# A graph kernel's edge stage: two packed gathers of active source rows per chunk, spread by one-hot products, and source sums taken over 256 edges

## Chip, cores and metric

The kernel runs on one core of a Trainium2 chip. The metric is the device time of one execution in microseconds (us); the median of three runs counts.

## The reference

There are 100,000 nodes with rows x of 32 values and 50,000 edges, sorted by dst. Cut to what matters:

```python
# L0: three rounds of means over incoming edges, then a layer norm
final = x / 4
for _ in range(3):
    x_k = segment_sum(x_k[src], dst) / max(indegree, 1)
    final = final + x_k / 4
y = layernorm(x + final)
# L1: two edge MLPs, summed by dst and by src, then a node MLP
fwd = mlp([y[dst], y[src], edge_attr], W1f, b1f, W2f, b2f)   # relu(relu(. W1 + b1) W2 + b2)
bwd = mlp([y[src], y[dst], edge_attr], W1b, b1b, W2b, b2b)
flow = concat([segment_sum(fwd, dst), segment_sum(bwd, src)])
out = layernorm(y + mlp(flow, W1n, b1n, W2n, b2n))
```

A node without incoming edges has zero means from the first round on, so its y is the layer norm of 1.25 x. A source node that has incoming edges is called active here.

## The kernel before

Edges lie in 98 chunks of 512 (`NCH`, `CE`), four tiles of 128 to a chunk (`U`). Node sums stay on chip in `node_sums`. The front part runs these stages after each other:

- Set-up (to 146 us of the span): ids, window places and degrees. From 31 us on GpSimd gathers `x[src]` into `ring`, four DMAs a chunk (L398); the ring holds 49 chunks.
- Lookups (146 to 285 us): for each edge, whether its source is active. SyncE loads two chunks' lanes at a time (`src_rows`, L862, two buffers, waiting on `off_ready`). ScalarE makes one-hots of them (L918, L922), TensorE looks the bits up (L798), VectorE takes them out (L608, L613). VectorE then numbers the active edges of a chunk (`slot`), and these are packed into two tiles of 128 (`CW`): the list `get_c`.
- Layer 0 (384 to 650 us): VectorE weighs the gathered rows (`products`, L691), TensorE sums them by dst (L828), VectorE adds them to `node_sums` (L709); SyncE stores the means in 49 groups (L870). Chunks 49 to 97 are gathered as the ring comes free.
- Layers 1 and 2 (654 to 1317 us): the same with two gathers a chunk from the means, by `get_c` (L415). Beside layer 2 the y rows are normed (`centre`, `spread_of`, `finish`, L717 to L741) and stored as `means[2]`, named `y_rows`.

The edge stage `edges_fast` (1317 to 2611 us) has one queue per engine, each looping over the chunks, tied by counting semaphores. `body(c)` of each engine does:

- TensorE (L1785): `flow_products(c-1)` (L1764, L1768), four transposes of `feat` (L1794, semaphore `turned`), the hidden product (L1798), `flow_sums(c-1)` (L1778, and the window sums L1480), `y_at_dst(c+1)` (L1754).
- ScalarE (L1837): places y at dst, casts `y_hi(c+1)`, copies `feat_t` after `turned`, casts `y_mid(c+1)`, `split(c-1)`, the hidden layer, `take_sums(c-1)`.
- VectorE (L1703): `add_windows(c-2)` with four one-hots (L1488, L1471), `y_split_rest(c+1)` (L1637), `flows(c-1)` (L1673), `same(c)` (L1714), `y_split_lo(c+1)` (L1642), `split_rest(c-1)` (L1679), picks (L1633), `split_lo(c-1)` (L1684), picks, `stage_get(c+2)` (L1628), `targets(c-1)` (L1693 to L1701, semaphore `put_ready`).
- GpSimd (L1570), body s: four gathers of y at src into `feat` (L1580) for chunk s, each followed by one of the four scatters (L1587) of chunk s-3, which add the backward sums to `backward[u % 2]`. A scatter waits for the one before it on its table to land. The body waits ahead of both for `put_ready` and `sums_ready` of chunk s-3, which VectorE and ScalarE give in their bodies s-2; TensorE needs the gathered rows in its body s.
- SyncE loads places, windows, ids and edge attributes.

`nodes_out` then runs the node MLP (2611 to 2910 us).

## Time and profile before

| | us |
|---|---|
| median of 3 runs | 2916.74 (2916.51 to 2919.14) |
| profiled execution | 2911.6 |
| its span | 2909.9 |
| TensorE busy in the span | 1705.7 (59%) |
| VectorE busy | 1898.5 (65%) |
| ScalarE busy | 1162.4 (40%) |
| GpSimd busy | 1974.7 (68%) |

GpSimd's busy time here is the issuing of indirect DMAs. The mean granted clock of TensorE is 0.67 of full speed. Shares of the span are means over stages with different limits, so the rows below are read by stage. The profile lies 5.1 us under the median.

### The profile page before, as it was taken

What the parts mean: (1) busy time and instruction counts of PE and PEld (TensorE: products, weight loads), DVE (VectorE), ACT (ScalarE), POOL (GpSimd) and SP (SyncE); (2) the same over time, 40 slices, a digit from 0 to 9 for tenths busy, and PEclk for the clock granted to TensorE, in tenths of its full rate; (3) what the DMA queues carried; (4) which work ended last, traced back from release to release, by engine and by line L of the source; (5) the groups of instructions that cost most, each with busy time, mean ns of one, the idle gap of its engine ahead of it and who ended that gap; (6) DMA issues with size and microseconds to landing.
All of it is one profiled execution on the core that took longest, in us unless ns stands there. A gap on an engine that the chain in (4) does not pass through costs nothing. (4 is left out here: it accounts for less than half of the span.)

```text
span 2909.9 us, 57493 instructions
## 1 busy us (share of the span) xinstructions
PE 1705.7 (59%) x17179; PEld 1181.0 (41%) x17179; DVE 1898.5 (65%) x5238; ACT 1162.4 (40%) x2555; POOL 1974.7 (68%) x1687
## 2 busy tenths in 40 slices
PE   0333467636665555545666566666666665648886
PEld 0222356533333223323444444444444444436664
DVE  4988977735555888885555555555555555536887
ACT  0088079934443444443222222222222222215664
POOL 5977557767776644425888888888888888873332
PEclk9999987756666555555555555555555555559998
DMA  1044024423333544444443444444334444427775
GB/s 41 3 97 99 10 74 129 129 69 92 114 114 95 114 107 106 112 106 99 60 66 60 64 62 62 63 61 63 62 62 63 65 61 64 63 23 196 193 187 130
DMA packets 507129, 250.54 MB, mean 86 GB/s; under 512 B 349266, under 2 KB 431256, under 8 KB 507008
## 3 DMA queue, kind: packets, MB, share of 16 engines
q1 hardware_dynamic: 301980, 197.39, 24.6%
q0 software_dynamic: 94080, 25.79, 11.9%
q10 hardware_dynamic: 110948, 26.02, 4.6%
q8 instruction: 42, 0.69, 0.1%
q14 instruction: 79, 0.65, 0.1%
HBM read 152.06 MB, written 96.96 MB: 86 GB/s over the span
## 5 line engine op out<-in xcount | busy, mean ns | idle before, releaser
L828 PE MATMUL bank<-spread,lanes 128*128 128x128 f32 (+1 forms) x1568 | 535.2, 502 | 381.7 <-ACT lanes L941 242.6
L1587 POOL DMA_INDIRECT backward<-h_sums,h_put_src x392 | 635.9, 1622 | 120.8 <-issue 63.5
L828 PEld LDWEIGHTS bank<-spread,lanes 128*128 128x128 f32 x1568 | 358.2, 288 | 558.1 <-ACT lanes L941 391.2
L398 POOL DMA_INDIRECT ring<-in_x_dram,src_get x392 | 447.4, 1141 | 187.7 <-issue 115.2
L1580 POOL DMA_INDIRECT h_feat<-y_rows,h_get_src x392 | 406.0, 1036 | 178.2 <-issue 116.4
L709 DVE TENSOR_TENSOR node_sums<-node_sums,bank 128x128 f32 (+1 forms) x784 | 277.1, 353 | 114.2 <-PE bank L828 23.4
L1642 DVE TENSOR_TENSOR h_y_lo<-h_y_rest,h_y_mid 128x512 bf16<-128x512 f32 x98 | 67.9, 693 | 433.5 <-ACT h_y_mid L1835 433.5
L415 POOL DMA_INDIRECT late<-means,get_c x196 | 188.5, 962 | 173.4 <-DVE spread L691 125.6
L1794 PE MATMUL bank<-ident,h_feat 128*80 128x128 f32 x392 | 104.0, 421 | 342.3 <-DMA h_feat<-y_rows,h_get_src 342.3
L1848 ACT COPY h_feat_t<-bank 80x512 f32<-80x512 f32 x98 | 57.0, 582 | 571.3 <-PE bank L1794 571.3
L941 ACT ACTIVATE lanes<-off,one 128x256 f32<-128x256 f32 (+1 forms) x294 | 170.2, 579 | 206.4 <-PE bank L828 200.5
L415 POOL DMA_INDIRECT ring<-means,get_c x196 | 194.3, 991 | 71.7 <-issue 59.4
L1798 PE MATMUL bank<-h_feat_t,w1e 80*128 80x512 f32 x196 | 203.4, 1142 | 65.7 <-ACT h_feat_t L1848 65.7
L1794 PEld LDWEIGHTS bank<-ident,h_feat 128*80 128x80 f32 x392 | 58.3, 175 | 360.8 <-DMA h_feat<-y_rows,h_get_src 185.6
L1754 PE MATMUL bank<-h_y_hi,h_pick 128*128 128x32 bf16 x1568 | 135.7, 187 | 27.1 <-DVE h_pick L1633 27.1
L1768 PE MATMUL bank<-w2e,h_hid 128*128 128x64 f32 x784 | 150.6, 354 | 0.0
L1768 PEld LDWEIGHTS bank<-w2e,h_hid 128*128 128x128 f32 x784 | 134.7, 259 | 31.8 <-issue 31.8
L1931 POOL COPY s_fb<-node_sums 128x512 f32 (+1 forms) x49 | 34.4, 702 | 164.1 <-PE bank L1958 157.2
L1488 DVE TENSOR_TENSOR node_sums<-node_sums,bank 128x128 f32 x392 | 109.8, 280 | 51.5 <-PE bank L1480 26.8
L1471 DVE TENSOR_SCALAR h_hot<-steps,hot_at 128x512 bf16<-128x512 f16 x392 | 143.2, 366 | 0.0
L1480 PE MATMUL bank<-h_lo,h_hot 128*128 128x32 bf16 x1568 | 141.1, 190 | 0.0
L1480 PE MATMUL bank<-h_mid,h_hot 128*128 128x32 bf16 x1568 | 141.1, 190 | 0.0
(263 smaller groups left out, 4750.5 us busy)
## 6 DMA issues: line engine op xcount, KB each, us to landing
means<-node_sums SPq DMA_DIRECT2D x98, 256.0 KB, 2.1
backward<-zeros SPq DMA_DIRECT2D x98, 256.0 KB, 2.7
h_y_win<-y_lanes SPq DMA_DIRECT2D x392, 64.0 KB
h_rows<-src_padded SPq DMA_DIRECT2D x98, 256.0 KB
node_sums<-lane_dram SPq DMA_DIRECT2D x49, 256.0 KB
y_rows<-y_out SPq DMA_DIRECT2D x49, 256.0 KB, 2.3
y_lanes<-y_out SPq DMA_DIRECT2D x49, 256.0 KB, 3.0
h_at<-place_dram SPq DMA_DIRECT2D x98, 128.0 KB
```

The costliest lines, as they stand in the source:

```text
L398: pool.indirect_dma_start(ring[n % RING][:, u, :], None, x, bass.IndirectOffsetOnAxis(get[SRC][:, n, u:u + 1].bitcast(U32), 0)).then_inc(g ...
L415: pool.indirect_dma_start(row[:, j, :], None, means[k - 1], bass.IndirectOffsetOnAxis(get_c[:, CW * c + j:CW * c + j + 1].bitcast(U32), 0) ...
L709: v.tensor_tensor(out=o, in0=o, in1=bank[n % 2][:, u * w * D:(u + 1) * w * D].rearrange("p (m d) -> p m d", m=w), op=ALU.add).then_inc(add ...
L828: ins = nc.tensor.matmul(bank[h][:, u * w:(u + 1) * w], lanes[h][:, u, :], spread[h][:, u * w:(u + 1) * w], start=True, stop=True)
L941: nc.scalar.activation(lanes[h][:, 0:t, :], off[:, 0:t, :], ACT.Relu, bias=one[:, 0:1], scale=-1.0).then_inc(lanes_ready, 1)
L1471: return nc.vector.tensor_scalar(hot[:, u, :], steps[:, :], hot_at[:, bass.ds(c, 1), u:u + 1].squeeze(1), None, ALU.is_equal)
L1480: ins = nc.tensor.matmul(banks[u // 2][:, at:at + w], hot[:, u, m * P:(m + 1) * P], part[:, u, 0:w], start=(i == 0), stop=(i == len(parts) ...
L1580: pool.indirect_dma_start(feat[h][:, u, D:2 * D], None, means[2], bass.IndirectOffsetOnAxis(ix_get[h][:, u:u + 1].bitcast(U32), 0)).then_i ...
L1587: pool.indirect_dma_start(backward[u % 2], bass.IndirectOffsetOnAxis(ix_put[1 - h][:, u:u + 1].bitcast(U32), 0), sums[1 - h][:, u, 0:D], N ...
L1768: ins = nc.tensor.matmul(o, hid[h][:, u * P:(u + 1) * P], w2e[:, :], start=False, stop=(u == U - 1))
L1794: ins = nc.tensor.transpose(bank[h][0:F, u * P:(u + 1) * P], feat[h][:, u, :], ident[:, :])
L1798: nc.tensor.matmul(hid_bank[:, :], w1e[:, :], feat_t[h][:, :], start=True, stop=True).then_inc(hid_mm, 1)
```

## The change

- Chunk gathers in the edge stage drop from four to two: only active sources are gathered, packed, by `get_c`, into `y_src`. The rows are cut into three bf16 parts (`src_hi`, `src_rest`, `src_mid`, `src_lo`) and spread to the edges by six products with one-hots of `slot` (`unpack`), into rows 96 to 127 of the transposed features.
- The rows of inactive sources come from `y0_rows`: during layer 0 the gathered x rows are kept in DRAM (`keep`), during layer 1 they are normed in half groups (`centre0`, `spread0`, `finish0`, `square0`, `root0`) with active edges set to zero.
- Equal sources are added up over 256 edges (`same` is 256 wide). The four scatters stay, in pairs, one table per pair.
- The GpSimd loop is written out; its waits stand on the DMAs.

The core of the diff:

```diff
 @@ front, gpsimd (L396)
                             if n >= RING:
                                 pool.wait_ge(spread_ready, n - RING + 1)
+                                pool.wait_ge(kept[(n - RING) % GATHERS], 16 * ((n - RING) // GATHERS + 1))
 @@ front, vector (L735 to L755)
+                        def centre0(g):
+                            h = g % 2
+                            lchain.body(g)
+                            dve.wait_ge(r0_in[h], 16 * (g // 2 + 1))
+                            lchain.step(v.tensor_reduce(avg[:, 0:HB], x_in[h][:, 0:HB, :], AX, ALU.add))
+                            hold(dve, y0_ready, g)
+                            v.scalar_tensor_tensor(out=z[:, 0:HB, :], in0=half_wide(avg), scalar=-1.0 / D,
+                                                   in1=x_in[h][:, 0:HB, :], op0=ALU.mult, op1=ALU.add).then_inc(z0_ready, 1)
+                        def spread0(g):
+                            dve.wait_ge(sq0_ready, g + 1)
+                            v.tensor_reduce(var[:, 0:HB], sq[:, 0:HB, :], AX, ALU.add).then_inc(var0_ready, 1)
+                        def finish0(g):
...
+                            v.reciprocal(inv[:, 0:HB], rs[:, 0:HB]).then_inc(inverted, 1)
...
+                            lchain.step(v.tensor_tensor(out=inv[:, 0:HB], in0=inv[:, 0:HB],
+                                                        in1=inactive[:, g * HB:(g + 1) * HB], op=ALU.mult))
...
+                            v.tensor_tensor(out=y_out[h][:, 0:HB, :], in0=z[:, 0:HB, :], in1=half_wide(inv),
+                                            op=ALU.mult).then_inc(y0_ready, 1)
                         for n in range(3 * NCH):
                             k, c = divmod(n, NCH)
                             products(n)
                             if c:
                                 adds(n - 1)
+                            if k == 1 and c >= 2:
+                                if c % 2:
+                                    spread0((c - 3) // 2)
+                                else:
+                                    if c >= 4:
+                                        finish0((c - 4) // 2)
+                                    centre0((c - 2) // 2)
+                            if k == 1 and c == NCH - 1:
+                                finish0(NG - 2)
+                                centre0(NG - 1)
+                                spread0(NG - 1)
+                                finish0(NG - 1)
 @@ front, sync (L860)
+                        def keep(n):
+                            q = n % GATHERS
+                            sp.wait_ge(*landed(n))
+                            hold(sp, kept[q], 16 * (n // GATHERS))
+                            sp.dma_start(rows0[:, n, :], ring[n % RING][:, :, :].rearrange("p u d -> p (u d)")
+                                         ).then_inc(kept[q], 16)
+                        saved = 0
                         for i in range(NCH // 2):
                             hold(sp, off_ready, 2 * i - 2)
                             sp.dma_start(src_rows[i % 2], lane_dram[2 * i:2 * i + 2, :].unsqueeze(0).broadcast_to(
                                 [P, 2, CE])).then_inc(rows_in[i % 2], 16)
+                            while i and saved < 20 + i * 20 // 49:
+                                keep(saved)
+                                saved += 1
...
 @@ front, scalar (L955)
                             lane_hots(n)
+                            if k == 1 and c >= 2:
+                                if c % 2:
+                                    root0((c - 3) // 2)
+                                else:
+                                    square0((c - 2) // 2)
 @@ edges, gpsimd (L1570)
+                        for n in range(NCH + 3):
+                            h = n % 2
+                            hold(pool, s_rest_ready, min(n, NCH) - 1)
+                            hold(pool, put_ready, n - 2)
+                            hold(pool, sums_ready, n - 2)
                             for u in range(U):
+                                if n < NCH and u % 2 == 0:
+                                    j = u // 2
                                     pool.indirect_dma_start(
+                                        y_src[h][:, j, :], None, means[2],
+                                        bass.IndirectOffsetOnAxis(get_c[:, CW * n + j:CW * n + j + 1].bitcast(U32), 0)
                                     ).then_inc(gathered[h], 16)
+                                if n >= 3:
+                                    if u % 2 == 0:
+                                        hold(pool, scattered[u // 2], 16 * (U // 2) * (n - 3))
                                     pool.indirect_dma_start(
+                                        backward[u // 2], bass.IndirectOffsetOnAxis(
                                             ix_put[1 - h][:, u:u + 1].bitcast(U32), 0),
+                                        sums[1 - h][:, u, 0:D], None, compute_op=ALU.add).then_inc(scattered[u // 2], 16)
 @@ edges, vector (L1627, L1708)
-                        def stage_get(c, h):
...
+                        def unpack_hots(c, h, j):
+                            hold(dve, slot_in[h], 16 * (j + 1))
+                            hold(dve, turned, c - 1)
+                            for a in range(CW):
+                                ins = v.tensor_scalar(unpack[h][:, a, :], slot_at[h][:, :], slot_of[:, a:a + 1], None,
+                                                      ALU.is_equal)
+                            ins.then_inc(unpack_ready, 1)
+                        def src_rest(c, h):
+                            hold(dve, s_hi_ready, c + 1)
+                            v.tensor_tensor(out=s_rest[:, :, :], in0=y_src[h][:, :, :], in1=s_parts[0][:, :, :],
+                                            op=ALU.subtract).then_inc(s_rest_ready, 1)
...
                             if ahead:
                                 y_split_rest(c + 1, 1 - h)
+                                hold(dve, turned, c + 1)
+                                src_rest(c + 1, 1 - h)
                             if lag:
                                 flows(c - 1, 1 - h)
                             hold(dve, rows_in[h], 16 * (j + 1))
-                            v.tensor_tensor(out=same[h][:, :, :], **same_id(rows[h][:, :], SRC, c)).then_inc(same_ready, 1)
+                            halves = [P, 2, 2, 2 * P]
+                            v.tensor_tensor(
...
                             if ahead:
                                 y_split_lo(c + 1)
+                                src_lo(c + 1)
...
-                            if not known(c, lambda c: c >= NCH - 2):
-                                hold(dve, gathered[h], 16 * U * (j + 1))
-                                stage_get(c + 2, h)
+                                unpack_hots(c + 1, 1 - h, j + h)
                             if lag:
                                 targets(c - 1, 1 - h)
 @@ edges, tensor (L1776, L1789)
                             for u in range(U):
-                                for i, part in enumerate((hi[h], mid_[h], lo[h])):
-                                    ins = nc.tensor.matmul(sums_bank[:, u * DS:(u + 1) * DS], same[h][:, u, :],
-                                                           part[:, u, D:], start=(i == 0), stop=(i == 2))
+                                for i, part in enumerate(parts):
+                                    nc.tensor.matmul(o, own, part[:, u, D:], start=(i == 0), stop=False)
+                                if u % 2:
+                                    ins = nc.tensor.matmul(o[:, D:], other, earlier[:, :], start=False, stop=True)
+                                else:
+                                    for i, part in enumerate(parts):
+                                        nc.tensor.matmul(o[:, 0:D], other, part[:, u + 1, D:2 * D], start=False, stop=(i == 2))
...
                             for u in range(U):
+                                nc.tensor.transpose(bank[h][0:F, u * P:(u + 1) * P], feat[h][:, u, :], ident[:, :])
+                            for a in range(CW):
+                                for i, part in enumerate(s_parts):
+                                    ins = nc.tensor.matmul(bank[h][3 * D:, :], part[:, a, :], unpack[h][:, a, :],
+                                                           start=(a == i == 0), stop=(a == CW - 1 and i == 2))
                             ins.then_inc(turned, 1)
 @@ edges, scalar (L1846)
+                        def src_hi(c, h, j):
+                            hold(act, gathered[h], 16 * CW * (j + 1))
+                            hold(act, turned, c)
+                            nc.scalar.copy(s_parts[0][:, :, :], y_src[h][:, :, :]).then_inc(s_hi_ready, 1)
...
                             hold(act, turned, c + 1)
+                            if ahead:
+                                src_hi(c + 1, 1 - h, j + h)
                             hold(act, hid_mm, c - 1)
+                            nc.scalar.copy(feat_t[h][:, :], bank[h][:, :]).then_inc(turned_out, 1)
                             if ahead:
                                 y_split_mid(c + 1)
+                                src_mid(c + 1)
```

Not shown: the store of `slot` to DRAM, small set-up operations, two more weight loads, the wider hidden weights, SyncE's loads of `slot_at` and of the `y0_rows` into `feat`, and the loads and stores around the half-group norms.

## Rows read from the trace of the kernel before

**Rows 1.** Busy time by engine in stretches: lookups, layer 1, edge stage; clock, DMA last.
```profile
146.00:285.00 139.00, 49.27 (x768) 36.61 (x768) 118.42 (x498) 127.69 (x191) 105.36 (x111) 1.00 0.42 102
654.00:918.00 264.00, 170.09 (x392) 102.14 (x392) 148.14 (x294) 117.72 (x294) 194.29 (x196) 0.65 0.37 110
1500.00:2500.00 1000.00, 638.16 (x9506) 437.81 (x9506) 542.57 (x1751) 271.70 (x612) 813.77 (x612) 0.56 0.41 63
```

**Rows 2.** Groups by line, 1500 to 2500 us: busy us, mean ns, idle before, releasers.
```profile
L1587 POOL DMA_INDIRECT backward<-h_sums,h_put_src x306 | 497.0, 1624 | 93.3 <-DMA backward<-h_sums,h_put_src 47.5 <-issue 45.7
L1580 POOL DMA_INDIRECT h_feat<-y_rows,h_get_src x306 | 317.5, 1038 | 93.3 <-issue 92.7 <-DMA backward<-h_sums,h_put_src 0.6
```

**Rows 3.** VectorE in order of time, edge stage: start us, duration us, operation, idle before.
```profile
2010.11 0.74 DVE L1714 TENSOR_TENSOR h_same<-h_rows,src_col 128x512 bf16<-128x512 int32 x1
2013.59 0.69 DVE L1642 TENSOR_TENSOR h_y_lo<-h_y_rest,h_y_mid 128x512 bf16<-128x512 f32 x1 [2.73 <-ACT h_y_mid L1835]
2014.20 0.42 DVE L1679 TENSOR_TENSOR h_rest<-h_flow,h_hi 128x256 f32<-128x256 f32 x1
2014.53 0.61 DVE L1633 TENSOR_SCALAR h_pick<-h_at,h_node_of 128x512 bf16<-128x512 f16 x2
2015.09 0.43 DVE L1684 TENSOR_TENSOR h_lo<-h_rest,h_mid 128x256 bf16<-128x256 f32 x1
2015.43 0.61 DVE L1633 TENSOR_SCALAR h_pick<-h_at,h_node_of 128x512 bf16<-128x512 f16 x2
...
2017.27 0.48 DVE L1701 TENSOR_SCALAR h_put_src<-h_put 128x4 int32<-128x4 f32 x1
```

**Rows 4.** All engines in order of time, layer 2: a pair of chunks.
```profile
1101.10 0.22 DVE L685 TENSOR_TENSOR late<-late,ring 128x64 f32<-128x64 f32 x1
1101.36 0.69 DVE L691 TENSOR_TENSOR spread<-late,into_c 128x512 f32<-128x512 f32 x1
...
1102.80 0.94 POOL L415 DMA_INDIRECT late<-means,get_c  x1 [1.68 <-DVE spread L691]
...
1105.18 0.63 ACT L946 ACTIVATE sq<-z 128x512 f32<-128x512 f32 x1 [3.37 <-DVE z L727]
...
1106.99 2.08 PE L828 MATMUL bank<-spread,lanes 128*128 128x256 f32 x4 [2.79 <-ACT lanes L941]
```

**Rows 5.** All engines in order of time, start of layer 1.
```profile
657.97 0.94 POOL L415 DMA_INDIRECT ring<-means,get_c  x1 [0.30 <-issue]
...
660.89 0.69 DVE L691 TENSOR_TENSOR spread<-ring,into_c 128x512 f32<-128x512 f32 x1 [1.98 <-DMA ring<-means,get_c]
```

**Rows 6.** TensorE in order of time, edge stage: one chunk's products.
```profile
2007.02 0.82 PE L1764 MATMUL bank<-h_b_part,h_ones 1*128 1x256 bf16 x3
2007.77 1.97 PE L1768 MATMUL bank<-w2e,h_hid 128*128 128x64 f32 x8
2011.34 1.08 PE L1794 MATMUL bank<-ident,h_feat 128*80 128x128 f32 x4 [1.61 <-DMA h_feat<-y_rows,h_get_src]
2013.09 2.08 PE L1798 MATMUL bank<-h_feat_t,w1e 80*128 80x512 f32 x2 [0.67 <-ACT h_feat_t L1848]
```

**Rows 7.** GpSimd in order of time, edge stage: two gather issues.
```profile
2002.05 1.40 POOL L1580 DMA_INDIRECT h_feat<-y_rows,h_get_src  x1 [0.30 <-issue]
...
2005.66 0.98 POOL L1580 DMA_INDIRECT h_feat<-y_rows,h_get_src  x1 [0.30 <-issue]
```

**Rows 8.** SyncE's loads, GpSimd's gathers and ScalarE's one-hots around the lookups.
```profile
47.45 6.99 SPq L862 DMA_DIRECT2D node_sums<-lane_dram  x3
...
50.71 1.28 ACT L918 ACT_TABLE_LOAD   x1 [50.71 <-DMA node_sums<-lane_dram]
...
70.95 60.18 POOL L398 DMA_INDIRECT ring<-in_x_dram,src_get  x1 [0.30 <-issue]
...
194.05 0.94 POOL L398 DMA_INDIRECT ring<-in_x_dram,src_get  x1 [0.30 <-issue]
...
154.89 0.72 ACT L922 ACTIVATE node_sums<-node_sums,one 128x512 bf16<-128x512 bf16 x1 [6.55 <-PE bank L798]
```

## What was predicted before the result was known

> **What bounds the kernel now.** I read the busy time by stage first, since the shares of the whole span mix stages. In the lookups ScalarE is busy 127.7 of 139 us, VectorE 118.4; in layer 1 GpSimd is busy 194.3 of 264 us, VectorE only 148.1; in the edge stage GpSimd is busy 814 of 1000 us [rows 1]. Next the groups by line: a scatter issue takes 1.62 us, a gather issue 1.04, and ahead of each stands 0.30 us (93.3 us over 306) that counts as idle and goes to "issue" or to an older scatter [rows 2]. Four of each make 4 x (1.62 + 0.30) + 4 x (1.04 + 0.30) = 13.07 us a chunk, and 306 scatters in 1000 us are 76.5 chunks, 13.07 us each. So GpSimd's issuing is the whole edge cycle, and TensorE waits for the gathered rows [rows 6].
>
> **Edge stage, GpSimd alone.** Two gather issues go: 2 x 1.34 = 2.7 us a chunk. If nothing else were late, the cycle would be 10.4 us. So I ask what is late next.
>
> **Edge stage, the new loop.** The order of the queues matters more than the count. Before, the gathers of chunk n are issued when `targets(n-3)` has set `put_ready`, in VectorE's body n-2, and TensorE wants the rows in its body n: two chunks of slack. Now they are still queued behind `put_ready` of chunk n-3, but `src_hi(n)` wants them in ScalarE's body n-1, and behind it wait, in their queues, ScalarE's `feat_t(n-1)` (and so TensorE's hidden product) and VectorE's `src_rest(n)`, `flows(n-2)`, `same` and all up to the next `targets`. That closes a loop of one chunk: gathered, `src_hi`, VectorE's body, `put_ready`, GpSimd, gathered. Its length is a floor for the cycle.
>
> From `src_hi` to `put_ready` (us from start to start where operations follow each other, [rows 3]; 64 columns on VectorE cost 0.22 [rows 4], and I take that for ScalarE's cast too): `src_hi` 0.22, `src_rest` 0.22, `flows` 0.34 (as the 256 columns of `rest`, 2014.20 to 2014.53), `same` 1.2, `y_lo` 0.61, `src_lo` 0.15, `rest` 0.33, two picks 0.56, `lo` 0.34, two picks 0.55, the two `unpack` one-hots 0.56 as the same form, `targets` 1.3. For `same` at 1024 columns I add 512 at the slope between 0.42 (256 columns) and 0.69 (512) to its 0.74 now, 1.3, less the overlap with what follows. `targets` took 1.7 us from the second picks' end (2016.04) to 2017.75, 0.4 of it waits and a stretched last step. Sum 6.4. `stage_get` lay under its neighbours and saves nothing.
>
> From `put_ready` to the rows: GpSimd's wake 0.75 (a VectorE step ends at 1102.05, the DMA that waits for it starts at 1102.80 [rows 4]), gather 0.94, two scatters 2 x (0.30 + 1.62), then the second gather 0.30 + 0.94, for it stands behind two scatters in the order u = 0, 1, 2; landing 1.85 (issue ends at 658.91, its consumer starts at 660.89, 1.98 later, and neighbours a little less [rows 5]). Sum 8.6. The loop is 6.4 + 8.6 = 15.0 us.
>
> Bounds: with the ordinary gap in place of the wake and a landing of 1.5 it is 14.2; with a landing 1.1 us longer, the most that I allow it, 16.1.
>
> **Edge stage, TensorE's own path.** At the granted 0.56, which is the lower level (1.2 GHz) most of the time, the path from `src_hi` on: `feat_t` is ready at 0.8, the hidden product 2.08, then it waits for `lo` until 4.1; 68 small products (12 to 20 for the wider sums, 48 windows) 1.9, `y_at_dst` 1.3, `flow_products` 2.7 (2007.02 to 2009.74), transposes 1.1 [rows 6], and the six new products of 512 columns. Three of 256 columns took 0.82, so I take 0.43 each, 2.6. Together 13.7, with handoffs 13.9. At the upper level it is far shorter. In either case it is under 15.0. But at the lower clock it too is over 13.07: TensorE's added work alone uses up what GpSimd saves.
>
> So I take 15.0 us for the 95 chunks that have the loop, 1425 us, plus 24 us to its start (two rounds of TensorE's path) and 34 at the end (the last body's 13.9 and the last two sets of scatters). That is 1483, against 98 x 13.07 + 4 x 1.92 = 1289 now (the rate, and the scatters that are left when the last gather is out): **+194**. With 13.9 it is +90, with 16.1 +299. The added loads (`slot_at`, `y0_rows`) are one chunk ahead on SyncE, as the edge attributes are now, with 41% of the DMA engines used; I cost them at nothing, and a late one would add its lateness to TensorE's path, which has 1 us to spare.
>
> **Lookups.** `keep` moves onto SyncE's queue, ahead of `src_rows`. At i = 1 the rule asks for 20 keeps at once, and the twentieth waits until chunk 19 has landed. SyncE sends i = 0 to 2 from 47.45 us on; GpSimd's 80th gather (80 rows of this line up to there) is issued only at 194.05, because one issue stood from 70.95 for 60.18 us while VectorE made one-hots [rows 8]. So i = 2 leaves at 194.05 + 0.94 + 1.85 + 0.3 = 197.1 and lands 3.2 us later (as the first did: sent at 47.45, awaited by ScalarE until 50.71). ScalarE's two steps of 0.7 then give chunk 4's one-hot from 201.1 on instead of 154.89 [rows 8]. ScalarE and VectorE have little room in this stage, VectorE's next steps wait for all lookups, and layer 0 for these: **+46**, all on the path. Afterwards one keep falls due every 6.7 us while the gathers come every 5, so nothing more is lost. GpSimd does not gain: with the ring full it waits for layer 0 anyway. Bounds: 40 (SyncE's and landing handoffs shorter) to 50.
>
> **Other edits of the front.** `slot` to DRAM, its four transposes and copies: their DMA hides under the building of the list, which comes behind; **+1** (0 to 3). In layer 0 the kept rows are ahead of need; 0.
>
> **Layer 1.** Now GpSimd's two gathers, (194.3 / 98) + 2 x 0.30 = 2.6 us a chunk [rows 1]. VectorE's own work is 148.1 / 98 = 1.5 busy, 1.66 with gaps. Per pair of chunks the half norms add four 256-column steps of 0.42, a reciprocal and a product, about 2.1: 5.4 a pair, 2.7 a chunk. Also ScalarE's square waits for `z`, and the next chunk's one-hots stand behind it: in layer 2 from that square's start to TensorE's end was 1105.18 to 1109.07 [rows 4], some 3.7 with a half square, while VectorE wants the sums after 2.9. With that stall a pair is 6.3 at the lower clock. I take 3.1 a chunk, since the clock here is 0.65: +48, and 6 for the last group's norm, which stands ahead of the last add and of layer 2: **+54** (+15 to +70).
>
> **Sum.** 46 + 1 + 54 + 194 = 295. On the profiled execution 2911.6 + 295 = 3206.6; its distance to the median, 5.1, is carried over: 3211.7, rounded to **3210**.
>
> **The rivals.**
> TensorE's path bounds: if the wake is an ordinary gap and landings are short, 13.9 remains: 2916.7 + 101 + 90 = 3108. For it: the two are only 1 us apart. Against: GpSimd's 0.75 stands at each such wait that I read in layer 2.
> No delay in the lookups: if GpSimd's stall of 60 us were shorter, or ScalarE had slack: 3164. Against: nothing in the diff touches that stall ahead of the lookups.
> The queue comes first after all (the other side): the loop counts for nothing and the cycle is GpSimd's 10.4: 2916.7 + 101 - 266 = 2752. It pays off below a loop of 12.0 us (13.07 less 101 / 98). For it: the GpSimd row is the only full one. Against: the loop's GpSimd and landing terms alone are 8.6, so VectorE would have to be done in 3.4, and its steps are long by measured rows.
> VectorE holds up GpSimd: its one-hots and `y_rest` right after `put_ready` (2.1 us) stretch the issues in the loop by as much: 95 x 2.1 = 200, 3410. Rows: beside VectorE's picks one gather took 1.40, beside its window one-hots another took 0.98 [rows 7], and one 60.18 [rows 8]; so mostly not with the short steps of this stage. The Trainium skill's page "SBUF — State Buffer", section "SBUF: two separate sides", says that the port shared by the two engines is an exclusive lock, so the loser waits for the whole instruction. By that rule this rival would hold in full; the 0.98 speaks against it, the 60.18 for it.
>
> **Chances.** Forecast 64%, TensorE's path 13%, no delay in the lookups 7%, VectorE holding GpSimd 6%, the queue first 7%, rest 3%. Range 3095 to 3320: it takes in TensorE's path, the lookups rival and the loop's upper bound, and leaves out the fast end and the port. Less than 0.2% either way is about what a measurement of this kernel can't tell from no change. Faster 0.08, same 0.01, slower 0.91.
>
> **What the changed profile would show.** SyncE's third `src_rows` load near 197 us, and layer 0 some 46 us later. Layer 1 near 3.1 us a chunk with GpSimd running ahead. In the edge stage a cycle near 15 us, GpSimd idle ahead of a gather with VectorE's `put_src` as the releaser, ScalarE's `src_hi` waiting for the gather, TensorE waiting behind `feat_t` and `lo`. I am wrong if GpSimd stays busy without gaps, or if `src_hi` starts at once.

## The result and the profile after

The changed kernel takes 3191.5 us (median of 4 runs, 3189.6 to 3196.7) against 2916.6 of before, a ratio of 1.094 with a 95% interval of 1.0925 to 1.0962. The forecast was 3210, with a range of 3095 to 3320. The profiled execution took 3192.7 us, its span is 3190.7, so 280.8 us more than the span of before.

I cut both traces at the same five events and compare the stretches between them.

| stretch (us) | before | after | difference | forecast |
|---|---|---|---|---|
| start to the flag of the list (`flag`) | 383.6 | 427.2 | +43.7 | +47 (46 + 1) |
| flag to layer 1's first gather | 270.7 | 270.5 | -0.1 | 0 |
| layer 1, to layer 2's first gather | 263.8 | 318.9 | +55.2 | +54 |
| layer 2, to the edge stage's first gather | 403.6 | 400.3 | -3.3 | 0 |
| edge stage, to the end of the last scatter | 1289.1 | 1475.8 | +186.7 | +194 |
| rest | 299.2 | 298.0 | -1.3 | 0 |

The busy time in the stretches that answer to [rows 1], lookups, layer 1 and edge stage: length, then busy us (and instructions) of PE, PEld, DVE, ACT and POOL, granted clock, share of the DMA engines, GB/s.
```profile
146.00:302.00 156.00, 39.63 (x624) 29.66 (x624) 96.04 (x396) 102.24 (x152) 118.33 (x124) 1.00 0.39 89
698.00:1016.00 318.00, 194.07 (x392) 111.18 (x392) 229.56 (x588) 143.61 (x393) 190.22 (x196) 0.55 0.43 130
1500.00:2500.00 1000.00, 670.24 (x9315) 430.44 (x9313) 536.08 (x1742) 251.04 (x670) 566.95 (x404) 0.66 0.41 66
```
In layer 1 VectorE has gone from 148 busy us to 230 and GpSimd's busy time hardly changed (194 and 190). In the edge stage no engine is full any more: GpSimd fell from 814 to 567 busy us, and it got slower all the same. That is the sign of a loop of waits, not of a full engine. The 3.3 us that layer 2 got shorter are not explained here.

**The lookups.** SyncE's DMA issues, then ScalarE where it goes on (start us, us, engine, line, operation; in brackets the idle time before and what ended it).
```profile
48.32 0.82 SPq L936 DMA_DIRECT2D node_sums<-lane_dram  x2
49.19 145.97 SPq L930 DMA_DIRECT2D rows<-ring  x20
195.21 0.90 SPq L936 DMA_DIRECT2D node_sums<-lane_dram  x2
...
198.97 0.72 ACT L1023 ACTIVATE node_sums<-node_sums 128x512 bf16<-128x512 f16 x1 [50.33 <-DMA node_sums<-lane_dram]
199.73 0.72 ACT L1027 ACTIVATE node_sums<-node_sums,one 128x512 bf16<-128x512 bf16 x1
```
Twenty kept rows stand between SyncE's second and third load of lookup rows, and ScalarE sits idle for 50.33 us until the third has landed. Its one-hot for chunk 4 comes at 199.73 instead of 154.89 [rows 8], 44.8 us later, and 43.7 of that are still there at the flag.

**The edge loop.** First the two groups that answer to [rows 2] (count, busy us, mean ns, idle before and its releasers), then GpSimd, ScalarE, VectorE's last step ahead of GpSimd and TensorE's last products, each in order of time, through one cycle. A cycle is the time from one chunk to the next.
```profile
L1720 POOL DMA_INDIRECT backward<-h_sums,h_put_src x269 | 426.4, 1585 | 82.0 <-issue 82.0
L1712 POOL DMA_INDIRECT h_y_src<-y_rows,get_c x135 | 142.9, 1058 | 351.4 <-DVE h_put_src L1849 330.7 <-issue 20.7
```
```profile
2009.93 1.60 POOL L1720 DMA_INDIRECT backward<-h_sums,h_put_src  x1 [0.30 <-issue]
2016.42 1.02 POOL L1712 DMA_INDIRECT h_y_src<-y_rows,get_c  x1 [4.90 <-DVE h_put_src L1849]
2017.75 1.57 POOL L1720 DMA_INDIRECT backward<-h_sums,h_put_src  x1 [0.31 <-issue]
2019.62 1.56 POOL L1720 DMA_INDIRECT backward<-h_sums,h_put_src  x1 [0.30 <-issue]
2021.49 1.02 POOL L1712 DMA_INDIRECT h_y_src<-y_rows,get_c  x1 [0.30 <-issue]
...
2009.52 0.24 ACT L2008 CAST h_s_part<-h_y_src 128x64 bf16<-128x64 f32 x1 [6.76 <-DMA h_y_src<-y_rows,get_c]
2024.45 0.24 ACT L2008 CAST h_s_part<-h_y_src 128x64 bf16<-128x64 f32 x1 [6.61 <-DMA h_y_src<-y_rows,get_c]
...
2015.47 0.17 DVE L1849 TENSOR_SCALAR h_put_src<-h_put 128x4 int32<-128x4 f32 x1
...
2020.42 2.56 PE L1960 MATMUL bank<-h_unpack,h_s_part 128*32 128x512 bf16 x6
```
Read it as a circle. `src_hi` starts at 2009.52, VectorE's `put_src` of that body ends at 2015.64 (6.1 us), GpSimd wakes at 2016.42, its second gather's issue ends at 2022.51, and 1.94 us later, at 2024.45, the next `src_hi` starts. The cycle is 14.93 us here, and 14.91 on average (`put_src` from 1522.9 to 2477.4, 64 steps). In every chunk GpSimd's gather waits some 5 us for `put_src` and ScalarE's cast some 7 us for the gather: each waits for the other. TensorE's last unpack product ends near 2022.98 (2020.42 + 2.56), 1.5 us before `src_hi`.

### The profile page after: what moved, and what is told of

Read it like the earlier page. It is cut to its first block and busy times, and to the rows that moved or that the text cites. A ratio compares the mean times of both kernels' runs of the same rounds, so it can differ in the third digit from the quotient of the medians.

```text
span 3190.7 us, 61082 instructions
## 1 busy us (share of the span) xinstructions
PE 1894.5 (59%) x18555; PEld 1261.5 (40%) x18555; DVE 2065.3 (65%) x5833; ACT 1208.0 (38%) x2851; POOL 1757.6 (55%) x1491
## 5 line engine op out<-in xcount | busy, mean ns | idle before, releaser
L892 PE MATMUL bank<-spread,lanes 128*128 128x128 f32 (+1 forms) x1568 | 557.4, 516 | 414.2 <-ACT lanes L1046 315.9
L1720 POOL DMA_INDIRECT backward<-h_sums,h_put_src x392 | 621.7, 1586 | 128.0 <-issue 118.5
L1712 POOL DMA_INDIRECT h_y_src<-y_rows,get_c x196 | 207.0, 1056 | 568.2 <-DVE h_put_src L1849 487.3
L1770 DVE TENSOR_TENSOR h_s_rest<-h_y_src,h_s_part 128x64 f32<-128x64 f32 x98 | 23.1, 235 | 572.8 <-ACT h_s_part L2008 572.8
L1965 PE MATMUL bank<-h_feat_t,w1e 128*128 128x512 f32 x196 | 178.5, 1009 | 328.7 <-ACT h_feat_t L2027 328.7
L2008 ACT CAST h_s_part<-h_y_src 128x64 bf16<-128x64 f32 x98 | 23.9, 244 | 639.0 <-DMA h_y_src<-y_rows,get_c 630.3
L1960 PE MATMUL bank<-h_unpack,h_s_part 128*32 128x512 bf16 x588 | 198.6, 491 | 0.0
L1965 PEld LDWEIGHTS bank<-h_feat_t,w1e 128*128 128x128 f32 x196 | 41.5, 264 | 386.5 <-ACT h_feat_t L2027 386.5
L1922 PE MATMUL bank<-w2e,h_hid 128*128 128x64 f32 x784 | 157.5, 366 | 0.0
L1922 PEld LDWEIGHTS bank<-w2e,h_hid 128*128 128x128 f32 x784 | 141.2, 270 | 34.1 <-issue 34.1
L1935 PEld LDWEIGHTS bank<-h_hi,h_same 128*128 128x128 bf16 x392 | 41.1, 105 | 279.5 <-DVE h_lo L1832 279.5
L1935 PE MATMUL bank<-h_hi,h_same 128*128 128x33 bf16 x392 | 64.2, 194 | 143.4 <-DVE h_lo L1832 143.4
```

What stands on the lines that cost most here:

```text
L892: ins = nc.tensor.matmul(bank[h][:, u * w:(u + 1) * w], lanes[h][:, u, :], spread[h][:, u * w:(u + 1) * w], start=True, stop=True)
L1712: pool.indirect_dma_start(y_src[h][:, j, :], None, means[2], bass.IndirectOffsetOnAxis(get_c[:, CW * n + j:CW * n + j + 1].bitcast(U32), 0 ...
L1720: pool.indirect_dma_start(backward[u // 2], bass.IndirectOffsetOnAxis(ix_put[1 - h][:, u:u + 1].bitcast(U32), 0), sums[1 - h][:, u, 0:D], ...
L1922: ins = nc.tensor.matmul(o, hid[h][:, u * P:(u + 1) * P], w2e[:, :], start=False, stop=(u == U - 1))
L1960: ins = nc.tensor.matmul(bank[h][3 * D:, :], part[:, a, :], unpack[h][:, a, :], start=(a == i == 0), stop=(a == CW - 1 and i == 2))
L1965: nc.tensor.matmul(hid_bank[:, :], w1e[:, :], feat_t[h][:, :], start=True, stop=True).then_inc(hid_mm, 1)
```

## Experiments

Times beside these runs: before took 2913 to 2915 us (medians), after is taken at 3191.5. Before's own executions in these sessions lie between 2912 and 2920 us, so a few us between two kernels say nothing. Cycles are means of VectorE's `put_src` starts over 850 to 960 us of the edge stage.

**The kept rows at another pace** (`e1_keep_late`).
```diff
-                            while i and saved < 20 + i * 20 // 49:
+                            while i and saved < i * 40 // 49:
```


> The changed kernel, but the kept rows are sent to DRAM at an even pace through the lookups (chunk i*40/49 at pair i) instead of twenty at once behind the second load. Theory (the delay of the lookups is SyncE's queue: the third load of lookup rows stands behind twenty kept rows): ScalarE's chunk-4 one-hot goes back from 199.7 to near 155 us and the whole kernel gets 44 us shorter, near 3147; layer 1 (319 us) and the edge stage stay as they are. Rival (the lookups are held up by GpSimd's stall of 60 us, or by the load of DMA traffic of the kept rows, not by the order on SyncE): under 15 us gained.

Measured: 3155.2 us, 36 less. ScalarE's one-hot of chunk 4 is at 155.61, the flag at 390.88. GpSimd's long issue is still there (60.20 us at 71.65). So SyncE's order was the cause: in after, SyncE's kept rows waited 141.9 us in all for gathers to land, so it was not traffic. GpSimd's long issue has its part in the delay: without those 59 us the 80th gather, issued at 192.46 in after, would by my estimate have been issued near 133, in time for the third load. So the delay took both, the long issue and the order on SyncE. The 7 us that were not won are in ScalarE's waits from 140 to 400 us (total, times, longest):
```profile
ACT node_sums L1023 <- DMA node_sums<-lane_dram: 7.0, 7, 1.7
```
At 40/49 a kept row still comes due about as fast as its gather lands, and the last loads wait for it. The last kernel below uses 30/49: this wait is 0.2 us and the flag is at 385.85, 2.3 after before.

**Both gathers ahead of the scatters** (`e2_gathers_first`).
```diff
-                            for u in range(U):
-                                if n < NCH and u % 2 == 0:
-                                    j = u // 2
+                            if n < NCH:
+                                for j in range(CW):
                                     pool.indirect_dma_start(
                                         y_src[h][:, j, :], None, means[2],
...
+                            for u in range(U):
                                 if n >= 3:
```


> The changed kernel, with GpSimd issuing both gathers of a chunk ahead of its four scatters (behind the same waits). Theory (a loop of one chunk through put_ready, GpSimd and the gathered rows sets the edge cycle): two scatters with their gaps, 2 x 1.87 = 3.7 us, leave the loop, 14.9 to 11.2 us; if TensorE's path (worked out at 13.9 us at the lower clock, seen done 1.4 us ahead) then binds, the cycle stops between 11.2 and 13.5 and TensorE waits less. So 140 to 350 us less in all, near 2840 to 3050. Rival (GpSimd's own work or a contention with VectorE sets the cycle): no change, since it issues the same number of DMAs.

Measured: 3071.0 us, 120 less; cycle 13.65. The loop through GpSimd would now be 14.9 - 3.7 = 11.2, so something else has taken over. ScalarE in order of time names it:
```profile
1999.84 0.24 ACT L2008 CAST h_s_part<-h_y_src 128x64 bf16<-128x64 f32 x1 [5.35 <-PE bank L1960]
2013.52 0.24 ACT L2008 CAST h_s_part<-h_y_src 128x64 bf16<-128x64 f32 x1 [5.43 <-PE bank L1960]
```
The same cast now waits for line 1960, the unpack products of the chunk before, whose operand it overwrites. That is TensorE's path, forecast at 13.9.

**Both gathers ahead of the waits** (`e3_gathers_early`): the two `hold` lines on `put_ready` and `sums_ready` move behind the gathers.
```diff
                             hold(pool, s_rest_ready, min(n, NCH) - 1)
-                            hold(pool, put_ready, n - 2)
-                            hold(pool, sums_ready, n - 2)
...
+                            if n < NCH:
+                                for j in range(CW):
...
+                            hold(pool, put_ready, n - 2)
+                            hold(pool, sums_ready, n - 2)
+                            for u in range(U):
```


> The changed kernel, with both gathers ahead of GpSimd's waits for put_ready and sums_ready, so that a gather no longer waits for the targets of the chunk whose scatters follow it. Theory: the loop is now two chunks long, 6.1 + 0.8 + 4 x 1.87 + 2 x 1.3 + 1.9 = 19 us for two, 9.5 a chunk, below GpSimd's own 10.4; so the cycle is set by the next bound, TensorE's path or GpSimd, 10.4 to 13.5 us: 130 to 430 us less, near 2760 to 3060, and no slower than with the gathers merely first. Rival (loop counts for little, TensorE's path was the bound all along): under 30 us gained here and with the gathers first.

Measured: 3068.4 us, cycle 13.58, the same as with the gathers merely first. Once TensorE's path binds, breaking the other loop altogether buys nothing.

**The second gather one scatter later** (`e4_gather_last`).
```diff
-                                if n < NCH and u % 2 == 0:
-                                    j = u // 2
+                                if n < NCH and u % 3 == 0:
+                                    j = u // 3
```


> The changed kernel, with the second gather of a chunk issued behind three scatters instead of two. Theory: the loop grows by one scatter and its gap, 1.87 us, 14.9 to 16.8 us a chunk; over 95 chunks +178 us, near 3370. Rival (TensorE's path or GpSimd's total work sets the cycle): no change, since the issues are the same in number; a part of it if the loop binds only at some chunks.

Measured: 3366.0 us, 174.5 more; cycle 16.76, 1.85 more. GpSimd issues exactly the same instructions, in another order, and each chunk pays for one scatter and its gap. This is the cleanest evidence for the loop.

**Two of six unpack products, in the changed kernel and in the one with early gathers** (`e5_two_products`, `e6_early_two_products`). The other four are left out, so the gathered rows are only rounded to bf16.
```diff
                             for a in range(CW):
-                                for i, part in enumerate(s_parts):
-                                    ins = nc.tensor.matmul(bank[h][3 * D:, :], part[:, a, :], unpack[h][:, a, :],
-                                                           start=(a == i == 0), stop=(a == CW - 1 and i == 2))
+                                ins = nc.tensor.matmul(bank[h][3 * D:, :], s_parts[0][:, a, :], unpack[h][:, a, :],
+                                                       start=(a == 0), stop=(a == CW - 1))
```


> The changed kernel with two of the six unpack products of a chunk on TensorE (the first of the three parts of each packed tile; the other four are left out, so the gathered rows are only rounded to bf16). Theory (the loop through GpSimd sets the cycle and TensorE has some 1.4 us to spare in it): the unpack products lie off the loop, so nothing is gained, 0 to 30 us, near 3180. Rival (TensorE's path sets the cycle): four products of 0.43 us at the lower clock, 1.7 us a chunk, 165 us less, near 3025.

> As the kernel with both gathers ahead of the waits (3068), and with two of the six unpack products a chunk, the other four left out. Theory (with the loop through GpSimd gone TensorE's path from the unpack products through the source parts to the next unpack products is the bound, 13.6 us a chunk): four products of 0.43 us at the lower clock leave it, 1.7 us a chunk, up to 165 us less, near 2905 to 2960; so the same edit that gives nothing in the changed kernel pays here. Rival (GpSimd or VectorE bounds at 13.6): under 30 us.

Measured: 3189.0 us for the first, 2.4 less than after, cycle 14.91: TensorE's products are off the loop. For the second 2797.7 us, 271 less than with all six, cycle 10.74: there they are on the path. The edit gives nothing or 271 us, depending on which loop is the longer. The gain is more than the four products take at the lower clock (165, as expected above), and the granted clock from 1600 to 2500 us went from 0.63 to 0.76; more on that below.

**Two sets of the source parts** (`e7_early_two_sets` with early gathers, `e10_two_sets_alone` without).
```diff
-..., [buf(f"s_part{i}", [P, CW, D], BF16) for i in range(3)]
+..., [pair(f"s_part{i}_", [P, CW, D], BF16) for i in range(3)]
...
                         def src_hi(c, h, j):
                             hold(act, gathered[h], 16 * CW * (j + 1))
-                            hold(act, turned, c)
-                            nc.scalar.copy(s_parts[0][:, :, :], ...
+                            hold(act, turned, c - 1)
+                            nc.scalar.copy(s_parts[0][h][:, :, :], ...
...
-                            hold(act, turned, c + 1)
                             if ahead:
                                 src_hi(c + 1, 1 - h, j + h)
+                            hold(act, turned, c + 1)
...
-                                hold(dve, turned, c + 1)
                                 src_rest(c + 1, 1 - h)
```


> As the kernel with both gathers ahead of the waits (3068), and with two sets of the source parts, so that ScalarE's first cast of the next chunk's rows goes ahead of its wait for this chunk's unpack products, and VectorE's work behind it starts earlier. Theory (TensorE's path, 13.6 us, holds 3 us in which it waits for VectorE's lo, which waits for the unpack products): the path at the lower clock becomes 2.7 + 1.1 + 2.6 + 0.8 + 2.0 + 1.9 + 1.3 = 12.4 and handoffs, some 12.6: 1 us a chunk, 70 to 150 us less, near 2920 to 3000; more if the clock rises with less waiting, down to GpSimd's 11. Rival (the wait for lo has another cause, such as the order on ScalarE): under 30 us.

> The changed kernel with two sets of the source parts and nothing else. Theory (the loop through GpSimd still holds the gathered rows back, so an earlier place for the cast has nothing to cast): the cycle stays at 14.5 to 15 us, 0 to 45 us gained, near 3150 to 3190, although the same edit gave 296 us once the gathers were early. Rival (the two sets are worth their gain by themselves): near 2900.

Measured: 2772.8 us with early gathers, 296 less than without the second set, cycle 10.48, granted clock 0.79. By itself 3181.9, 10 less than after, cycle 14.87 (0.04 less). The two edits together save 419 us, one gives 123 alone and the other 10. TensorE's products in the two kernels, from 1600 us on (behind the bar busy us, then mean ns), first with early gathers alone, then with the two sets:
```profile
L1960 PE MATMUL bank<-h_unpack,h_s_part 128*32 128x512 bf16 x439 | 191.2, 608 | 0.0
L1922 PE MATMUL bank<-w2e,h_hid 128*128 128x64 f32 x584 | 143.7, 428 | 0.0
```
```profile
L1959 PE MATMUL bank<-h_unpack,h_s_part 128*32 128x512 bf16 x492 | 137.8, 423 | 0.0
L1921 PE MATMUL bank<-w2e,h_hid 128*128 128x64 f32 x657 | 103.1, 306 | 0.0
```
Neighbouring records overlap, so the mean is longer than a product's share: 191.2 / 439 is 0.44 us, 137.8 / 492 is 0.28. The expected 12.6 us was summed at the lower clock (1.2 GHz). With these products mostly at the upper one (2.4 GHz) the path falls to GpSimd's own 10.4 or under it, and that is then the bound.

**Is it TensorE's waiting that the clock follows?** (`e11_early_fill`, `e12_early_fill_18`): in the kernel with early gathers, added products that nothing reads, ahead of the flow sums, eight or eighteen.
```diff
+                            for _ in range(8):
+                                nc.tensor.matmul(bank[1 - h][3 * D:, 0:2 * D * U], ones16[:, 0:D],
+                                                 b2_part[0][:, :, :].rearrange("p u w -> p (u w)"), start=True, stop=True)
                             if lag:
                                 flow_sums(c - 1, 1 - h)
```


> As the kernel with both gathers ahead of the waits (3068, granted clock 0.63 in the edge stage, TensorE waiting 3 us a chunk for lo), with eight added products of 256 columns that nothing reads, in front of the flow sums, where TensorE waits. By the slope of the three bias products (0.82 us at the lower clock) they take 2.2 us. Theory (the waits of TensorE keep the clock at its lower level, and part of the gain of the two-products and two-sets kernels was the clock): the clock in the edge stage rises above 0.7 and the cycle falls by 1 us or more, 100 to 250 us less in all, though TensorE does more. Rival (the clock follows nothing that the wait changes, the gain there was all order): clock within 0.03 of 0.63, and no gain or up to 50 us lost.

> As the kernel with eight added products in TensorE's wait for lo, but with eighteen, which nothing reads. The eight took 1.04 us at the upper clock and left 1.2 of the 2.2 us of waiting, with the clock at 0.62; eighteen take 2.3 us at the upper clock and close the wait. Theory (the wait for lo is what the clock falls after): the clock of the edge stage goes over 0.7 and the time falls by over 60 us. Rival (the clock falls there whatever fills the wait): clock 0.60 to 0.65; no gain, and if the added products then run at the lower clock, up to 2 us a chunk lost, 3070 to 3260.

Measured: 3069.4 and 3082.0 us, against 3068.4 without. The stretch from 1600 to 2600 us of the kernel with early gathers, with eight and with eighteen added products:
```profile
1600.00:2600.00 1000.00, 769.60 (x10150) 502.95 (x10149) 585.85 (x1905) 275.24 (x736) 634.82 (x441) 0.63 0.42 72
```
```profile
1600.00:2600.00 1000.00, 842.41 (x10744) 552.80 (x10744) 583.67 (x1899) 273.50 (x730) 633.66 (x440) 0.62 0.44 72
```
```profile
1600.00:2600.00 1000.00, 927.71 (x11516) 625.55 (x11513) 584.02 (x1907) 274.32 (x732) 642.24 (x440) 0.69 0.43 72
```
Eight products took half of the wait and left the clock at 0.62. Eighteen closed it, brought TensorE to 928 busy us of 1000 and the clock to 0.69, between what the two sides expected, and the cycle stayed at 13.66. Why that clock didn't pay, the products say (eighteen added, the added ones first):
```profile
L1968 PE MATMUL bank<-h_b_part,h_ones 1*32 1x256 bf16 x1314 | 188.2, 302 | 0.0
L1960 PE MATMUL bank<-h_unpack,h_s_part 128*32 128x512 bf16 x438 | 172.6, 558 | 0.0
L1922 PE MATMUL bank<-w2e,h_hid 128*128 128x64 f32 x592 | 145.7, 428 | 0.0
```
The added products take 0.14 us each (188.2 / 1314), where 0.22 would be half of a 512-column product at the lower level; the flow products (L1922) take 428 ns as before and the unpack products 558 instead of 608. So much of the path still ran at the lower level. The wait lies where the level is mostly the upper one already, as part of a cycle of the kernel with early gathers shows (the clock is the third number from the end):
```profile
2007.50:2009.00 1.50, 1.50 (x5) 0.45 (x3) 0.00 (x0) 0.00 (x0) 1.20 (x2) 0.50 0.29 11
2010.50:2012.00 1.50, 1.12 (x2) 0.30 (x2) 1.50 (x3) 0.93 (x3) 1.19 (x2) 1.00 0.25 19
2012.00:2013.50 1.50, 0.00 (x0) 0.00 (x0) 1.50 (x6) 0.57 (x2) 0.68 (x1) 0.75 0.13 48
2013.50:2015.00 1.50, 1.14 (x41) 1.15 (x42) 1.49 (x6) 0.68 (x2) 0.00 (x0) 0.50 0.78 209
```
In this cycle TensorE has the upper level around its waits and the lower one in the stretch in which it is full. So my theory, that filling this wait brings the clock and the clock the time, falls for eight and isn't borne out by eighteen. What in the two-sets kernel lifts the clock to 0.79 stays open, and so does how its 296 us divide between the order and the clock.

**The square of the half norms one chunk later** (`e8_square_later`), behind the next one-hots on ScalarE.
```diff
-                            if k == 1 and c >= 2:
+                            if k == 1 and c >= 3:
                                 if c % 2:
-                                    root0((c - 3) // 2)
+                                    square0((c - 3) // 2)
                                 else:
-                                    square0((c - 2) // 2)
+                                    root0((c - 4) // 2)
...
+                                root0(NG - 2)
                                 square0(NG - 1)
```


> The changed kernel, with ScalarE's square and root of the half norms in layer 1 moved by one chunk, behind the next chunk's one-hots instead of ahead of them. Theory (part of layer 1's growth is a stall: one-hots behind the square, TensorE late, VectorE's add waits 0.4 to 0.8 us): layer 1 goes from 319 to 280 to 300 us, 20 to 40 less in all, near 3155 to 3170; the rest, six more steps of VectorE a pair, stays. Rival (VectorE's own steps are all of it): under 8 us.

Measured: 3158.0 us, 33 less; layer 1 takes 281.7 instead of 318.9, 37 less. VectorE's waits in layer 1, first after, then this kernel:
```profile
DVE node_sums L724 <- PE bank L892: 34.9, 43, 1.4
DVE node_sums L724 <- issue: 21.8, 41, 0.7
```
```profile
DVE node_sums L724 <- issue: 16.2, 39, 0.7
...
DVE node_sums L724 <- PE bank L892: 3.8, 9, 0.5
```
The wait for TensorE is nearly all that went (31 us). Of the 55 us that layer 1 grew by, 37 were a stall that an order on ScalarE made; the other 18 are what is left, and I put them down to VectorE's added steps.

**All four together** (`e9_all`): early gathers, two sets, the later square, and the kept rows at 30/49.

> Gathers ahead of the waits, two sets of the source parts, the later square in layer 1, and the kept rows sent at i*30/49 (slower than the i*40/49 that left ScalarE 7 us of waiting for lookup rows). If the stages are independent, the savings add: 2773 for the edge order, less 43 for the lookups, less 37 for layer 1: near 2693, 0.923 of before. Rival (a saving in one stage is given back in the next, as layer 1 ran ahead of layer 2's gathers): 2710 to 2740.

Measured: 2695.6 us, 0.925 of before (95% interval 0.9228 to 0.9272), 496 less than the change as it stands. The stages add up: 2693 was expected, and the four executions lie between 2689 and 2701. GpSimd from 1500 to 2300 us:
```profile
L1721 POOL DMA_INDIRECT backward<-h_sums,h_put_src x304 | 496.6, 1634 | 102.5 <-issue 87.8 <-DVE h_put_src L1850 13.5 <-DMA backward<-h_sums,h_put_src 1.2
L1710 POOL DMA_INDIRECT h_y_src<-y_rows,get_c x153 | 155.9, 1019 | 46.6 <-issue 46.0 <-ACT h_sums L1993 0.6
```
Nearly all idle time ahead of its issues is now the fixed gap ("issue", 0.3 us each); the cycle is 10.41, as the forecast had it for GpSimd alone. What the change saves is there, but only where nothing waits in a circle.

## Why the prediction was right, step by step

The forecast's unrounded 3211.7 was 20 us too long: 14 of them are in the stages below, and 6 come from the distance of profile to median, which was carried over as 5.1 and is -1.2 in after.

**Lookups, +46: 43.5 at layer 1's first gather.** The mechanism is as told. The third load left at 195.21, forecast 197.1, mostly because GpSimd's 80th gather was issued at 192.46 in this trace and at 194.05 in that of before [rows 8]. The bounds of 40 to 50 held. The other edits of the front, +1, are 2.3 by the last kernel's flag.

**Layer 1, +54: 55.2.** The total is right, its parts shifted. Per pair of chunks I had 5.4 us without and 6.3 with the stall, and took 6.2, because the clock had been 0.65; it fell to 0.55, and from one square to the next it is 6.28 on average (709.31 to 1004.65, 47 pairs). Without the stall it is 5.49 (710.25 to 968.32, in the kernel with the later square). The last group's norm, put at 6, takes 4.6 (1006.72 to 1011.28). GpSimd runs ahead, as forecast, and then waits for the end of the layer:
```profile
1016.68 0.94 POOL L428 DMA_INDIRECT late<-means,get_c  x1 [69.02 <-DMA means<-node_sums]
```

**Edge stage, +194: 186.7.** The 1289 us for before were right to 0.1. The loop of 15.0 is 14.91, which over 95 chunks is some 8 us, about the 7.3 by which the stage came out under the forecast. Of its two halves, `src_hi` to `put_ready` is 6.1 (forecast 6.4), and from there to the rows it is 8.8 (8.6). GpSimd's wake is 0.78 (0.75), the landing of the gathered rows 1.94 (1.85), a gather's issue 1.02 (0.94), a scatter's and its gap 1.87 (1.92). So the mechanism was right and not only its sum. TensorE's path was put at 13.9 and is 13.6 where it binds; GpSimd alone at 10.4 and is 10.41.

**The rivals.** TensorE's path bounds: not here, it was 1.5 us too short, but it is next in line, as both kernels with earlier gathers show. No delay in the lookups: no, the third load and ScalarE's 50 us say so. GpSimd's queue first: its price of 2752 is near what the version with the loop and TensorE's path removed takes (2773), so the saving was real; it was behind two loops. VectorE holds up GpSimd: not by the 2.1 us a chunk of this rival. In the cycle shown the issues are 1.02, 1.57, 1.56 and 1.02 us; the first two lie beside VectorE's window sums, one-hots and `y_rest`, the other two beside an idle VectorE. Over the stage the mean scatter is 1585 ns against 1624 [rows 2], and the mean gather 1058; against 1.56 and 1.02 that is an estimated 0.1 us a chunk. Even with VectorE busy for 641 of 800 us, in the last kernel, the mean scatter is 1634.

Single issues are held up all the same. The kernel before, GpSimd and VectorE:
```profile
2019.87 2.05 POOL L1587 DMA_INDIRECT backward<-h_sums,h_put_src  x1 [0.30 <-issue]
2019.78 0.68 DVE L1637 TENSOR_TENSOR h_y_rest<-h_y_win,h_y_hi 128x512 f32<-128x512 f32 x1
```
This scatter starts 0.09 us into `y_rest`, a step with two operands from SBUF, and takes 2.05 us instead of the usual 1.59. The long issue of the set-up is of the same kind. It takes 60.2 us in every kernel of this document, and in before, from 70.95 on [rows 8], it stands beside 98 such steps of VectorE without a gap (from 70.77 to 129.83):
```profile
L556 DVE TENSOR_TENSOR node_sums<-lane_no,node_sums 128x512 bf16<-128x512 f32 x98 | 59.1, 692 | 0.0
L560 DVE SCALAR_TENSOR_TENSOR node_sums<-node_sums 128x392 f32<-128x392 f32 x1 | 0.6, 567 | 0.0
```
It ends at 131.13, 0.82 us after the last of these two groups (at 130.31), and 0.82 us behind them in after, in the kernel with the kept rows later and in the last kernel too. The Trainium skill's page "SBUF — State Buffer", section "SBUF: two separate sides", has a VectorE step that reads two operands from SBUF and a GpSimd operation that reads SBUF exclude each other for a whole instruction. The scatter of 2.05 us agrees with that. The issue of 60.2 us goes further: GpSimd got in at none of the 97 borders between the steps. No run here moves VectorE's steps, so both are a fit in time and not a test.

**What I didn't forecast** is that the change loses by the order of a few instructions. I had the loop of 15.0 and TensorE's path of 13.9 as fixed; both fell to edits of a few lines.

## What to carry to other kernels

Fewer instructions on the full engine help only if they don't tie a queue into a circle that spans fewer chunks: before counting savings, follow one wait from an operation back to itself, and divide its length by the number of chunks it spans. When such a loop is found, the second longest must be looked for at the same time, since removing one alone gave 123 us and the second alone 10, but both 419. A DMA or a cast that is moved onto a queue takes everything behind it along: twenty stores ahead of one load cost 44 us, since the last of them waited for a late gather, and one square ahead of the one-hots in each pair of chunks cost 37.

## What was unexpected of the hardware

TensorE's granted clock rose from 0.63 to 0.79 in the edge stage when a cast on ScalarE was no longer behind the unpack products, and its 512-column products went from 0.44 to 0.28 us each; the gain was 296 us, where 70 to 150 had been worked out at the lower level. How much of it the clock gave isn't shown. Added products in TensorE's longest wait took its busy time from 770 to 842 and 928 us of 1000, but the clock only from 0.63 to 0.62 and 0.69, and the time not at all: the added products ran mostly at the upper level, and the flow products stayed at 428 ns. So a busy engine alone didn't bring the upper level here, and these runs don't say what did.

One indirect DMA's issue on GpSimd took 60.2 us in every kernel here, as long as VectorE's unbroken run of steps with two operands from SBUF beside it, and single scatters took up to 2.34 us instead of 1.57 beside such steps in the last kernel, although the mean hardly shows it.
